# Reordering the last three quads of a convolution and channel-mixing kernel

**Profiler page.** How to read it: one execution, slowest core, us unless ns; L and a number is a source line. 1 busy time by engine, 2 the same in 40 slices (tenths; PEclk the granted TensorE clock), 3 DMA queues, 4 the chain that set the end, 5 groups by cost and what they waited for, 6 DMA issues and landing times.

```text
span 355.2 us, 6034 instructions
## 1 busy us (share of the span) xinstructions
PE 332.7 (94%) x1542; PEld 271.6 (76%) x1542; DVE 278.7 (78%) x295; ACT 245.5 (69%) x416; POOL 138.7 (39%) x174
## 2 busy tenths in 40 slices
PE   5499976999999999999999999999999999999975
PEld 5388764788888888888888888787888878888853
DVE  4777786788888888888888787878888787879663
ACT  5367895777777777777777777766766676767572
POOL 4240602244444444444444444434344445454000
PEclk9999995999999999999999999999999999999998
DMA  7932642568889998989898989898989989896655
GB/s 271 343 163 89 222 167 89 180 223 347 343 340 349 343 361 315 360 313 363 297 344 312 369 302 355 313 356 303 352 318 340 358 324 364 287 357 263 263 203 236
DMA packets 29032, 104.75 MB, mean 295 GB/s; under 512 B 3231, under 2 KB 3487, under 8 KB 20960
## 3 DMA queue, kind: packets, MB, share of 16 engines
q1 hardware_dynamic: 29024, 104.66, 78.8%
HBM read 35.97 MB, written 33.55 MB: 196 GB/s over the span
## 4 chain that ended last, share of the span: by engine, by line
PE 77%; DMA 7%; issue 6%; ACT 5%; DVE 5%; DVEq 0%; ACTq 0%
PE bank L372 43%; PE bank L412 8%; PE bank L413 7%; PE bank L414 7%; DMA ybuf<-conv_sb 6%; PE bank L390 4%; PE bank L380 3%; PE bank L466 2%; ACT table L588 2%; DVE out_sb L696 1%; DVE mix_f L682 1%; ACT conv_sb L535 1%; PE bank L442 1%; DMA table<-in_net 1%; DVE mix_lo L687 1%
## 5 line engine op out<-in xcount | busy, mean ns | idle before, releaser
L535 ACT ACTIVATE conv_sb<-bank 128x512 f32<-128x512 f32 x128 | 76.8, 600 | 67.4 <-PE bank L372 67.2
L661 DVE TENSOR_TENSOR x_lo<-x_sb,x_hi 128x2064 fp32r<-128x2064 f32 x30 | 69.4, 2315 | 38.3 <-ACT x_hi L528 37.5
L372 PE MATMUL bank<-x_hi,toep_hi 128*128 128x512 f32 x256 | 86.1, 418 | 2.9 <-ACT conv_sb L535 2.9
L309 POOL COPY a_pair<-table 128x128 f32 (+1 forms) x32 | 35.7, 1115 | 124.1 <-PE bank L380 123.8
L372 PE MATMUL bank<-x_hi,toep_lo 128*128 128x512 f32 x256 | 82.2, 403 | 0.0
L372 PE MATMUL bank<-x_lo,toep_hi 128*128 128x512 f32 x256 | 81.9, 402 | 0.0
L675 DVE TENSOR_TENSOR ybuf<-ybuf 128x2048 fp32r<-128x2048 f32 x31 | 70.7, 2281 | 0.0
L561 ACT ACTIVATE out_sb<-bank,beta 128x512 f32<-128x512 f32 x95 | 65.5, 690 | 4.2 <-PE bank L414 3.8
L313 POOL COPY a_diag<-table 64x128 f32 (+1 forms) x64 | 61.1, 955 | 9.2 <-POOL a_diag L313 4.6
L528 ACT ACTIVATE x_hi<-x_sb 128x2064 fp32r<-128x2064 f32 x32 | 61.5, 1923 | 3.3 <-DMA x_sb<-in_x 3.2
L372 PEld LDWEIGHTS bank<-x_hi,toep_lo 128*128 128x128 f32 x256 | 49.4, 193 | 12.3
(11 more groups left out here) (77 smaller groups left out, 296.5 us busy)
## 6 DMA issues: line engine op xcount, KB each, us to landing
x_sb<-in_x SPq DMA_DIRECT2D x32, 1032.0 KB, 7.7
ybuf<-conv_sb SPq DMA_DIRECT2D x128, 256.0 KB, 4.4
out<-out_sb SPq DMA_DIRECT2D x31, 1024.0 KB, 7.0
ybuf<-conv_sb SPq DMA_DIRECT2D x2, 512.0 KB, 5.4
out<-out_sb SPq DMA_DIRECT2D x2, 512.0 KB, 2.6
out_sb<-in_toep SPq DMA_DIRECT2D x1, 640.0 KB, 5.4
x_sb<-in_mats SPq DMA_DIRECT2D x1, 512.0 KB, 4.4
ybuf<-out_sb SPq DMA_DIRECT2D x1, 512.0 KB, 7.6
```

Source lines behind the costliest of these rows:

```text
L309: nc.gpsimd.tensor_copy(a1_pair[:, par], table[0][:, here, :]).then_inc(pair_in, 1)
L372: last = mm(o, w[:, d, g, :], v[:, par, g, :, d:d + J], start=i + d == 0, stop=i + d == 3)
L535: nc.scalar.activation(conv_sb[:, par, g, :], conv_ps[g % banks][:, :], ACT.Copy).then_inc(conv_out, 1)
L661: nc.vector.tensor_tensor(x_lo[:, par].rearrange("p g s j -> p (g s j)"), x_sb[:, par].rearrange("p g s j -> p (g s j)"), x_hi[:, par].rea ...
```

**Old kernel.**

- time, median of 3 runs: 355.49 us (353.7 to 356.08)
- profiled execution: time / span: 357.06 us / 355.2 us
- busy share of TensorE matmuls: 94%
- VectorE: 78%
- ScalarE: 69%
- GpSimd: 39%
- granted TensorE clock, mean: 0.981
- DMA, mean: 295 GB/s

**Reference program.**

```python
def _L0_cond_ref(x, c, weight, c_weight, bias):
    out = lax.conv_general_dilated(x, weight, window_strides=(1,), padding=[(4, 4)],
                                   dimension_numbers=('NCH', 'OIH', 'NCH'), feature_group_count=4)
    ctx = jnp.einsum('nd,od->no', c, c_weight)
    return out + ctx[:, :, None] + bias[None, :, None]
...
def _L1_cond_ref(x, embedding, W0, b0, W1, b1, W2, b2, weight, bias_k):
    h = jax.nn.gelu(embedding @ W0 + b0, approximate=False)
    h = jax.nn.gelu(h @ W1 + b1, approximate=False)
    att = jax.nn.softmax((h @ W2 + b2) / T, axis=-1)
    agg_w = jnp.einsum('bk,koi->boi', att, weight[..., 0])
    agg_b = att @ bias_k
    return jnp.einsum('boi,bih->boh', agg_w, x) + agg_b[:, :, None]
...
x = x + _L0_cond_ref(...)
x = x + _L1_cond_ref(...)    # the same form for L2 and L3
x = x + _L2_cond_ref(...)
x = x + _L3_cond_ref(...)
```

**Patch.** The order of the last quads, their banks and their stores.

On TensorE the loop ends one pair of quads sooner. Conv 31 then runs with only the composes of quads 30 and 31 between its groups; the mixes of quad 29, which alternated with it, follow. The mixes of quad 30 use the four convolution banks, those of quad 31 the two mix banks and the two compose banks. ScalarE and VectorE follow that order; the high part of the last y is made half by VectorE (samples 0 and 1) and half by ScalarE (samples 2 and 3), which made both halves. Quads 30 and 31 are stored sample by sample, and the result of quad 31 goes to the place of an older x.

```diff
+        def mix_bank(q, s):
+            if isinstance(q, int) and q == NQ - 2:
+                return conv_ps[s]
+            if isinstance(q, int) and q == NQ - 1:
+                return (mix_ps[0], mix_ps[1], pair_ps, comp_ps)[s]
+            return mix_ps[s % 2]
+        def result(q, par, s):
+            if isinstance(q, int) and q == NQ - 1:
+                return x_sb[:, 0].rearrange("p g s j -> p (g s j)")[:, s * QP * J:(s + 1) * QP * J]
+            return out_sb[:, par, s, :]
...
@@ SyncE
-            for q in range(NQ - 3, NQ - 1):
-                store(q, q % 2)
-            for h in range(2):
-                sp.wait_ge(out_act, 3 * (NQ - 1) + h + 1)
-                sp.wait_ge(out_dve, NQ + h)
...
+            store(NQ - 3, 1)
+            def store_part(q, par, s):
...
+                rows = slice(q * 128, q * 128 + 128)
+                sp.dma_start(out_h[rows, s * QP * J:(s + 1) * QP * J], result(q, par, s)).then_inc(stored[par], 16)
+            for s in (0, 2, 3, 1):
+                store_part(NQ - 2, 0, s)
+            for s in range(S):
+                store_part(NQ - 1, 1, s)
...
@@ TensorE
-            with pe.Fori(PEEL // 2, NQ // 2) as it:
+            with pe.Fori(PEEL // 2, NQ // 2 - 1) as it:
                 step(2 * it, 0)
                 step(2 * it + 1, 1)
+            step(NQ - 2, 0)
+            conv(NQ - 1, 1, 0)
+            compose_lower(NQ - 2, 0)
+            conv(NQ - 1, 1, 1)
+            compose_upper(NQ - 2, 0)
+            conv(NQ - 1, 1, 2)
             compose_lower(NQ - 1, 1)
-            for s in range(S // 2):
-                mix(NQ - 2, 0, s)
+            conv(NQ - 1, 1, 3)
+            mix(NQ - 3, 1, 0)
             compose_upper(NQ - 1, 1)
-            for s in range(S // 2, S):
+            for s in range(1, S):
+                mix(NQ - 3, 1, s)
+            for s in range(S):
                 mix(NQ - 2, 0, s)
             for s in range(S):
                 mix(NQ - 1, 1, s)
...
@@ ScalarE
-            step(NQ - 1, NQ // 2 - 1, 1, NQ // 2)
-            finish(NQ - 3, 0, 1, 3)
...
+            conv_copy(NQ - 1, NQ // 2 - 1, 1, 3)
+            finish(NQ - 3, NQ // 2 - 2, 1, 0)
+            finish(NQ - 3, NQ // 2 - 2, 1, 2)
+            act.wait_ge(mix_done, 4 * (NQ - 2))
+            mix_high(NQ - 1, 1)
+            finish(NQ - 3, NQ // 2 - 2, 1, 3)
+            act.wait_ge(moved[1], 16 * G * (NQ // 2))
+            nc.scalar.activation(y_hi[:, 1, :, S // 2:, :], y_sb[:, 1, :, S // 2:, :], ACT.Copy).then_inc(yhi_set, 1)
             finish(NQ - 2, NQ // 2 - 1, 0, 0)
-            mix_high(NQ - 1, 1)
-            act.wait_ge(moved[1], 16 * G * (NQ // 2))
-            act.wait_ge(mix_done, 4 * (NQ - 2))
-            for h in range(2):
-                nc.scalar.activation(y_hi[:, 1, :, 2 * h:2 * h + 2, :], y_sb[:, 1, :, 2 * h:2 * h + 2, :],
-                                     ACT.Copy).then_inc(yhi_set, 1)
...
@@ VectorE
-            step(NQ - 1, NQ // 2 - 1, 1, NQ // 2 - 1)
+            y_high(NQ - 2, NQ // 2 - 1, 0)
+            dve.wait_ge(mixlo_set, NQ - 2)
+            mix_full(NQ - 2)
+            y_low(NQ - 2, 0)
+            mix_low(NQ - 2, 0)
+            dve.wait_ge(mixlo_set, NQ - 1)
             mix_full(NQ - 1)
-            mix_low(NQ - 1, 1)
-            finish(NQ - 2, NQ // 2 - 1, 0, 1)
-            for h in range(2):
-                dve.wait_ge(yhi_set, NQ + h)
+            finish(NQ - 3, NQ // 2 - 2, 1, 1)
+            def y_low_half(h):
+                dve.wait_ge(*((yhi_first, 1) if h == 0 else (yhi_set, NQ)))
                 half = (slice(None), 1, slice(None), slice(2 * h, 2 * h + 2))
                 nc.vector.tensor_tensor(y_lo[half], y_sb[half], y_hi[half].bitcast(F32),
                                         ALU.subtract).then_inc(ylo_set, 1)
+            mix_low(NQ - 1, 1)
+            dve.wait_ge(moved[1], 16 * G * (NQ // 2))
+            nc.vector.tensor_copy(y_hi[:, 1, :, 0:S // 2, :], y_sb[:, 1, :, 0:S // 2, :]).then_inc(yhi_first, 1)
+            y_low_half(0)
+            y_low_half(1)
+            finish(NQ - 2, NQ // 2 - 1, 0, 1)
             finish(NQ - 1, NQ // 2 - 1, 1, 1)
             finish(NQ - 1, NQ // 2 - 1, 1, 3)
```

More of the change, by code:

```diff
@@ L182, in cond_resid_kernel @@
         yhi_set, ylo_set, a3_in = sem("yhi_set"), sem("ylo_set"), sem("a3_in")
+        yhi_first = sem("yhi_first")
         pair_in, a21_ps, a21_set, comp_done = sem("pair_in"), sem("a21_ps"), sem("a21_set"), sem("comp_done")
@@ L271, in _ @@
             step(NQ - 1, 1)
-            for q in range(NQ - 3, NQ - 1):
-                store(q, q % 2)
-            for h in range(2):
-                sp.wait_ge(out_act, 3 * (NQ - 1) + h + 1)
-                sp.wait_ge(out_dve, NQ + h)
[L278 to L282, removed]
+            store(NQ - 3, 1)
+            def store_part(q, par, s):
+                if s % 2 == 0:
+                    sp.wait_ge(out_act, 3 * q + s // 2 + 1)
+                elif s == 3 and q < NQ - 1:
+                    sp.wait_ge(out_act, 3 * q + 3)
+                else:
+                    sp.wait_ge(out_dve, q + 1 + s // 2)
+                rows = slice(q * 128, q * 128 + 128)
[4 more added lines that the diff above has]
+                store_part(NQ - 1, 1, s)
+            sp.wait_ge(stored[0], 16 * (NQ // 2 - 1 + S))
+            sp.wait_ge(stored[1], 16 * (NQ // 2 - 1 + S))
         @block.gpsimd
@@ L397, in mix @@
                 if s == 0:
-                    pe.wait_ge(yhi_set, q + 1)
+                    pe.wait_ge(*((yhi_first, 1) if isinstance(q, int) and q == NQ - 1 else (yhi_set, q + 1)))
                     pe.wait_ge(ylo_set, q + 1)
@@ L401, in mix @@
                 if isinstance(q, int) and q == NQ - 1 and s == S // 2:
-                    pe.wait_ge(yhi_set, NQ + 1)
+                    pe.wait_ge(yhi_set, NQ)
                     pe.wait_ge(ylo_set, NQ + 1)
-                if s == 3:
+                if isinstance(q, int) and q == NQ - 2:
+                    pe.wait_ge(conv_out, 4 * (NQ - 1) + s + 1)
+                elif isinstance(q, int) and q == NQ - 1 and s < 2:
+                    pe.wait_ge(out_act, 3 * (NQ - 3) + s + 2)
+                elif isinstance(q, int) and q == NQ - 1:
+                    pe.wait_ge(*((a21_set, 2 * NQ) if s == 2 else (mixf_set, 2 * NQ)))
+                elif s == 3:
                     pe.wait_ge(out_dve, q + 1)
@@ L410, in mix @@
                 v_hi, v_lo = y_hi[:, par, :, s, :], y_lo[:, par, :, s, :]
-                o = mix_ps[s % 2][:, :].rearrange("p (h j) -> p h j", h=QP)
+                o = mix_bank(q, s)[:, :].rearrange("p (h j) -> p h j", h=QP)
                 mm(o, m_hi, v_hi, start=True, stop=False)
@@ L558, in finish @@
                 act.wait_ge(mix_done, 4 * q + s + 1)
-                if s == 0:
+                if s == 0 and not (isinstance(q, int) and q == NQ - 1):
                     wait(act, stored[par], 16 * it)
-                nc.scalar.activation(out_sb[:, par, s, :], mix_ps[s % 2][:, :], ACT.Identity,
+                nc.scalar.activation(result(q, par, s), mix_bank(q, s)[:, :], ACT.Identity,
                                      bias=beta[:, bass.ds(S * q + s, 1)]).then_inc(out_act, 1)
@@ L640, in _ @@
             step(NQ - 2, NQ // 2 - 1, 0, NQ // 2 - 1)
-            step(NQ - 1, NQ // 2 - 1, 1, NQ // 2)
-            finish(NQ - 3, 0, 1, 3)
-            a21_copy(NQ - 1, 1)
-            finish(NQ - 2, NQ // 2 - 1, 0, 0)
-            mix_high(NQ - 1, 1)
-            act.wait_ge(moved[1], 16 * G * (NQ // 2))
-            act.wait_ge(mix_done, 4 * (NQ - 2))
-            for h in range(2):
-                nc.scalar.activation(y_hi[:, 1, :, 2 * h:2 * h + 2, :], y_sb[:, 1, :, 2 * h:2 * h + 2, :],
-                                     ACT.Copy).then_inc(yhi_set, 1)
+            finish(NQ - 4, 0, 0, 3)
+            conv_copy(NQ - 1, NQ // 2 - 1, 1, 0)
+            a21_copy(NQ - 2, 0)
+            conv_copy(NQ - 1, NQ // 2 - 1, 1, 1)
+            mix_high(NQ - 2, 0)
+            conv_copy(NQ - 1, NQ // 2 - 1, 1, 2)
+            a21_copy(NQ - 1, 1)
+            conv_copy(NQ - 1, NQ // 2 - 1, 1, 3)
[6 more added lines that the diff above has]
+            nc.scalar.activation(y_hi[:, 1, :, S // 2:, :], y_sb[:, 1, :, S // 2:, :], ACT.Copy).then_inc(yhi_set, 1)
+            finish(NQ - 2, NQ // 2 - 1, 0, 0)
             finish(NQ - 2, NQ // 2 - 1, 0, 2)
@@ L693, in finish @@
                 dve.wait_ge(mix_done, 4 * q + s + 1)
-                if s == 1:
+                if s == 1 and not (isinstance(q, int) and q == NQ - 1):
                     wait(dve, stored[par], 16 * it)
-                nc.vector.tensor_scalar(out_sb[:, par, s, :], mix_ps[s % 2][:, :],
+                nc.vector.tensor_scalar(result(q, par, s), mix_bank(q, s)[:, :],
                                         beta[:, bass.ds(S * q + s, 1)], None, ALU.add).then_inc(out_dve, 1)
```

**Forecast.** TensorE was taken to bound the steady part, with the change acting only on the last 20 us. Bank waits (2.3 + 0.6) and clock (1.6) save 4.5, new waits cost about 1.1: 355.5 - 3.4 = 352.1 us, range 350.3 to 354.3.

**Outcome.** The edit hardly moved the run time (-0.49%).

| | before | after |
|---|---|---|
| time, median of 20 runs | 354.22 us (352.9 to 356.08) | 352.79 us (351.6 to 354.15) |
| ratio, 95% interval | | 0.9951 (0.9936 to 0.9965) |
| profiled execution: time / span | 357.06 / 355.2 us | 353.33 / 351.5 us |

The kernel became 0.5% faster, by 1.7 us (0.0049 x 354.22; the interval is 1.2 to 2.3 us); the two medians of the table lie 1.43 us apart. The profiled execution of the kernel before took longer (357.06 us) than any of its 20 timed runs. The two spans differ by 3.7 us, but 1.76 us of that had arisen before the change acts. So both tails are measured from one point, the end of the first convolution of quad 31: there compose_lower 30 begins, at 332.27 us in the kernel before and at 330.51 us after.

The account below looks back on a forecast made before the run.

Parts of the forecast that it names:

- TensorE's gain: Last 20 us: bank waits and slow clock go, 4.5 us, less about 1.1 of new waits; TensorE ends 3.4 us earlier.
- The clock: Nine matmuls after the long wait in quad 30: 3.30 us at 0.51 become 1.7 at full speed, 1.6 saved.
- a stretch of 3.30 us: Time the forecast gave the nine matmuls after the long bank wait in quad 30, at a granted clock of 0.51.
- the waits of 2.31 and 0.58 us: TensorE's waits for a bank, after three mixes of quad 30 and before the last mix; both go, 2.3 + 0.6.
- the new waits: Last mix of quad 29 and first mix of quad 31 wait for VectorE's or copy work, together about 1.1 us lost.
- that the stores cost nothing: End of kernel: output of quads 29 to 31 is out by about 351.5 us, before the forecast end of 352.1.
- a halved last store: The last store, 512 KB before the change, is halved; with 3 MB leaving at the end, this is worth nothing.
- the forecast's own drain: Quads 29 to 31 put out 3 MB from about 343 us at 375 GB/s: 8.4 us, to about 351.5.
- The feared way out: New short waits lower the clock; 15 more slow matmuls in quads 30 and 31 cost 2.7 us, ending at 356.4.
- The base: Time of the kernel before from which the forecast subtracted its gain: 355.5 - 3.4 = 352.1 us.

**Why the forecast had the direction right and twice the size.**

The forecast was 3.4 us faster; measured were 1.7 us (ratio 0.9951, interval 0.9936 to 0.9965). All tails here run from one reference point, the end of the first convolution of quad 31, to the end of the span; the last bias is finish of the last sample.

**Main cause.** TensorE's last work ends 3.25 us sooner (15.81 instead of 19.06 us to the start of the last bias), and the stores give 1.31 us of it back (4.43 instead of 3.12 us from the end of the last bias). The tail went from 22.93 to 20.99 us, 1.94 us, which lies inside the timed interval of 1.2 to 2.3 us.

**TensorE's gain: forecast 3.4, measured 3.25, right in sum.** Two things make it up. The clock: behind TensorE's wait in the kernel before, nine matmuls ran at a granted clock of 0.51 and 0.53 in two executions, the lower of the two levels (1.2 GHz), 0.43 us each where others take 0.23. After the change the longest wait in the stretch is 0.56 us and the clock stays at 1.00. The forecast put this at 1.6 us, read from a stretch of 3.30 us that cuts off part of the nine matmuls. They took 3.99 us, and nine at full clock take 2.35 in the kernel with the changed banks alone, so the size comes out all the same. Filling the wait of the kernel before with nine unused matmuls, and changing nothing else, kept the clock up as well (in the one execution traced) and brought the kernel to 0.9950 (0.9927 to 0.9973), with the last bias 1.17 us sooner and a tail 1.03 us shorter. The order: in the kernel before with the changed banks and nothing else, the last bias began 17.49 us behind the reference point at full clock and 19.02 at half clock; with the whole change it is 15.81. So 1.2 to 1.5 us are the clock, and the remaining 1.7 to 2.1 us came with the new order and the split of the high part of the last y. The earlier work of VectorE fits that (mix_full 31 begins 6.81 us behind the reference point instead of 10.25, 3.44 us earlier where the forecast had 3.5), but no run takes order and split apart.

The Trainium skill, page "TensorE: Matmul & The Clock Gate", section "Part 1: The HAM clock gate", puts back-to-back matmuls of 512 columns at 426.7 ns on the lower level and about 216 ns on the upper; the traces agree on the lower (0.43 us) and show a little more on the upper (0.23 us).

**Not told apart: earlier work and free banks.** The forecast let the waits of 2.31 and 0.58 us go because mix_full 31 starts earlier and because eight banks are free, and didn't say what each is worth; for the new waits it set 1.1 us against them. Those were 0.31 and 0.56 us, so the sum held. But the banks by themselves bring no gain that can be measured: the kernel before with those banks alone came to 0.9989 (0.9967 to 1.0011). The wait didn't go, it moved to the next mix and grew to 2.79 us, because the mixes of quad 31 need y_low, which VectorE starts behind mix_low and a bias. The wait for the bank had hidden the wait for that work. No run has the new order with the old banks, so whether the banks are needed beside it stays open.

**Wrong: that the stores cost nothing.** The forecast said that 3 MB from about 343 us on take 8.4 us, to about 351.5, and set against that only the loss of the gain from a halved last store. The duration was right: the DMA engines were busy for 8.40 us at 374 GB/s. Two terms were missing. The store of quad 29, which waits for its whole quad, was issued 10.7 us behind the reference point (341.20 - 330.51), just where the forecast let the bytes start (343 - 332.27), but the first bytes moved 0.8 us later, at 11.5; and 1.1 us pass between the last byte and the end of the span. 11.5 + 8.4 + 1.1 is the 21.0 us measured; the forecast's own drain, with the 1.1, would have ended at 20.2, and not at 19.5 (22.93 - 3.4). That it is bytes, and when they start, was shown three ways in the traces: without the store of quad 29 the stretch behind the last bias fell from 4.43 to 3.51 us (ratio 0.9912); with quad 29 stored by sample, the same bytes but started 3.7 us sooner, it fell to 3.61 (ratio 0.9928, whose interval, 0.9895 to 0.9961, still holds the changed kernel's 0.9951); with fewer, larger stores for quads 30 and 31 it was not shorter but 4.78 (ratio 0.9954).

The Trainium skill, page "DMA: Bandwidth & Descriptors", section "Anatomy of one DMA — SWDGE (gpsimd) path", says of transfers issued by GpSimd that most of the fixed cost is the receipt from the target memory after the last byte. The stores here are issued by SyncE; the 1.1 us that this trace shows between the last bytes and the end would fit, but no run here separates the receipt from the rest.

**The feared way out did not come.** The forecast's strongest counter-case was that the new short waits lower the clock as well. Waits of 0.31 and 0.56 us left it at 1.00 throughout the 27 matmuls around them, and in all four traced kernels with the new order the last bias began 15.81 or 15.82 us behind the reference point.

**The base.** The 352.1 us forecast was counted down from a median of three runs, 355.49 us; over 20 runs the kernel before has 354.22. The absolute time came within 0.7 us (352.79) by luck: the base was 1.3 us high, and by the medians the gain was put 2.0 us too large (3.4 instead of 1.43).

**What to carry to other kernels.**

When a tail is made shorter, work out the output that is still to leave, from the moment its first byte can go, plus the time from last byte to end: if that ends later than the engines, start the older stores sooner (here storing quad 29 by sample shortened the traced tail from 20.99 to 20.18 us; the ratios, 0.9951 and 0.9928, don't settle it). A wait for a buffer is only worth its length if the next instruction is not waiting for the same late engine; follow that engine's chain first. A wait on TensorE can cost more than its length: behind waits of 2.31 and 2.79 us the half clock put off TensorE's end by another 1.2 and 1.5 us here. Unused matmuls in the wait are a cheap way to see how much.

**What the runs showed that was not expected.**

- The same wait of 2.79 us, in the same kernel (the one before with the changed banks alone), was followed by matmuls at a granted clock of 1.00 in one execution and of 0.54 in another, on another chip; the tails were 21.84 and 22.90 us. One profile of a kernel can therefore flatter it: that first execution took 353.18 us, next to the lowest of its ten, whose median was 354.22.
- Where the slow matmuls began differed: in one execution of the kernel before right behind the wait of 2.31 us, in another three matmuls later, while nine matmuls were slow and the tail was the same both times (22.93 and 22.92 us).
- Nine spare matmuls moved the time as much as the whole change did (0.9950 and 0.9951), although their traced tail is 0.9 us longer (21.90 and 20.99 us); the interval of the first, 0.9927 to 0.9973, holds both.
